# A two-layer transformer block: the second layer's mixtures of experts in two halves of the tokens

### What does this kernel compute?

```python
def _L1_ffn_ref(x, router_w, router_bias, gate_w, up_w, down_w, sgate_w, sup_w, sdown_w):
    logits = flat.astype(jnp.float32) @ router_w.T + router_bias
    scores = jax.nn.softmax(logits, axis=-1)
    topk_scores, topk_idx = jax.lax.top_k(scores, TOPK)
    topk_scores = topk_scores / jnp.clip(topk_scores.sum(axis=-1, keepdims=True), 1e-12, None)
    h = jax.nn.silu(jnp.einsum('nd,ehd->neh', flat, gate_w)) * jnp.einsum('nd,ehd->neh', flat, up_w)
    expert_out = jnp.einsum('neh,edh->ned', h, down_w)
    sel = jnp.take_along_axis(expert_out, topk_idx[:, :, None], axis=1)
    out = (sel * topk_scores.astype(flat.dtype)[:, :, None]).sum(axis=1)
    out = out + jax.nn.silu(flat @ sgate_w.T) * (flat @ sup_w.T) @ sdown_w.T
x = x + 0.5 * _L1_ffn_ref(_layernorm(x, axis=-1), ...)
x = x + _L1_attn_ref(_layernorm(x, axis=-1), L1_attn_Wqkv, L1_attn_Wo)
x = x + 0.5 * _L1_ffn_ref(_layernorm(x, axis=-1), ...)
```

### What does the change do?

The tokens of a second-layer mixture are treated as two halves of 1024. Each half has its own padded list of 64 tiles (128 in all, 32 groups), its own DRAM tensor of input rows by slot and its own tensor of results. Rows of xn are scattered from SBUF to their slots by indirect DMA: those of the first half in the dispatch phase, those of the second at the start of the expert phase. The inverse and the gathers of inputs are gone from these mixtures, and so is the store of xn to `xn_rows`. The expert phase loads each group from the slots' tensor. When the 16 groups of the first half are stored, GpSimd gathers the first half's 32 result tiles within the expert phase; the combine gathers the other 32, without a ring, with one semaphore for each token tile. The slots are filled with zeros once, in the first attention's score phase (16 stores of 8 tiles). `v_all`, `attn_tok` and `got` share one region of SBUF. The first layer's mixtures keep the old path.

```diff
+            blank = sc.sb("blank", [P, BLANK, D])
+            blank_set, blanked = sc.sem("blank_set"), sc.sem("blanked")
...
+            if blanks is not None:
+                pool.memset(blank[:, :, :], 0.0).then_inc(blank_set, 1)
+                pool.wait_ge(blank_set, 1)
+                for x_slots in blanks:
+                    for part in x_slots.rearrange("(j i p) d -> j p i d", i=BLANK, p=P):
+                        pool.dma_start(part, blank[:, :, :]).then_inc(blanked, 16)
...
-    def __init__(self, sc, ms, place, weight, y_dram, x_sb):
-        self.RING = 16
-        self.K, self.place, self.weight, self.y_dram, self.x_sb = ms.K, place, weight, y_dram, x_sb
-        self.got = sc.sb("got", [P, self.RING, D])
-        self.row_in = [sc.sem(f"row_in{i}") for i in range(self.RING)]
+    def __init__(self, sc, ms, place, weight, y_dram, x_sb, got):
+        self.K, self.place, self.weight, self.y_dram, self.x_sb, self.got = ms.K, place, weight, y_dram, x_sb, got
+        self.parts = ms.PARTS
+        self.HELD = N // P // ms.PARTS * ms.K if ms.PARTS > 1 else 0
+        self.row_in = [sc.sem(f"row_in{t}") for t in range(NT)]
         self.added = sc.sem("added")
     def rows(self, c):
@@ -649,24 +662,27 @@
     def pool(self, pool, c):
         for n, t, k in self.rows(c):
-            if n >= self.RING:
-
-                pool.wait_ge(self.added, n - self.RING + 1)
-            pool.indirect_dma_start(self.got[:, n % self.RING, :], None, self.y_dram,
-                                    bass.IndirectOffsetOnAxis(ap=self.place[:, k, t:t + 1], axis=0))\
-                .then_inc(self.row_in[n % self.RING], 16)
+            if n >= self.HELD:
+                gather_row(pool, self, n, t, k).then_inc(self.row_in[t], 16)
     def dve(self, dve, c):
         for n, t, k in self.rows(c):
-            dve.wait_ge(self.row_in[n % self.RING], 16 * (n // self.RING + 1))
+            if n >= self.HELD and k == 0:
+                dve.wait_ge(self.row_in[t], 16 * self.K)
             if k:
                 dve.wait_ge(self.added, n)
             w = self.weight[:, t, k:k + 1] if self.K > 1 else 0.5
-            dve.scalar_tensor_tensor(self.x_sb[:, t, :], self.got[:, n % self.RING, :], w, self.x_sb[:, t, :],
+            dve.scalar_tensor_tensor(self.x_sb[:, t, :], self.got[:, n, :], w, self.x_sb[:, t, :],
                                      ALU.mult, ALU.add).then_inc(self.added, 1)
     def wait_x(self, eng, c):
         eng.wait_ge(self.added, 4 * (c + 1) * self.K)
+
+
+def gather_row(pool, c, n, t, k):
+
+    return pool.indirect_dma_start(c.got[:, n, :], None, c.y_dram[n * c.parts // (NT * c.K)],
+                                   bass.IndirectOffsetOnAxis(ap=c.place[:, k, t:t + 1], axis=0))
...
-        most = (N * top + experts * (P - 1)) // P
-        self.TILES = -(-most // 4) * 4
+        self.PARTS = 2 if top > 1 else 1
+        most = (N * top // self.PARTS + experts * (P - 1)) // P
+        self.PART_TILES = -(-most // 4) * 4
+        self.TILES = self.PART_TILES * self.PARTS
...
+            if PARTS == 1:
+                sp.dma_start(xn_dram.rearrange("(t p) d -> p t d", p=P), xn[:, :, :]).then_inc(xn_out, 16)
...
+            if PARTS > 1:
+                dve.tensor_copy(steps_f[:, 0:E], tiles_i[:, 0:E])
+                then(dve.tensor_copy(steps_f[:, E:], tiles_i[:, E:]))
+                then(dve.tensor_scalar(steps_f[:, E:E + 1], steps_f[:, E:E + 1], float(ms.PART_TILES), None, ALU.add))
+            adds = steps_f if PARTS > 1 else tiles_f
...
+class Slots:
+
+
+    def __init__(self, sc, ms, xn, place, x_slots):
+        self.ms, self.xn, self.place, self.x_slots = ms, xn, place, x_slots
+        self.x_in = [sc.sb(f"x_in{i}", [P, 4, D]) for i in range(4)]
+        self.scattered = [sc.sem(f"scattered{i}") for i in range(ms.PARTS)]
+        self.brought = [sc.sem(f"brought{i}") for i in range(4)]
+
+    def scatter(self, pool, part):
+        for t in range(part * NT // self.ms.PARTS, (part + 1) * NT // self.ms.PARTS):
+            for k in range(self.ms.K):
+                pool.indirect_dma_start(self.x_slots[part], bass.IndirectOffsetOnAxis(ap=self.place[:, k, t:t + 1], axis=0),
+                                        self.xn[:, t, :], None).then_inc(self.scattered[part], 16)
+
+    def bring(self, sp, g, t_done):
+        part, first = g * 4 // self.ms.PART_TILES, g * 4 % self.ms.PART_TILES == 0
+        if first:
+            sp.wait_ge(self.scattered[part], 16 * self.ms.K * NT // self.ms.PARTS)
+        if g >= 4:
+            sp.wait_ge(t_done, g - 3)
+        at = (g * 4 - part * self.ms.PART_TILES) * P
+        sp.dma_start(self.x_in[g % 4][:, :, :], self.x_slots[part][at:at + BANK, :].rearrange("(i p) d -> p i d", p=P))\
+          .then_inc(self.brought[g % 4], 16)
+
+    def wait(self, eng, slot, uses):
+        eng.wait_ge(self.brought[slot], uses * 16 + 16)
...
+            if slots:
+                slots.scatter(pool, 0)
+                return
...
-                        inverse.pe(pe, 2 * (n - 1), 2 * n)
...
-                inverse.dve(dve, 2 * n, 2 * n + 2)
...
-            gathers.units(pool, first_units, ms.TILES // gathers.unit, t_done)
+            for part in range(1, ms.PARTS):
+                slots.scatter(pool, part)
+
+            for par in range(2):
+                pool.wait_ge(stored[par], 16 * (ms.PART_TILES // 8))
+            for n in range(combine.HELD):
+                gather_row(pool, combine, n, n // ms.K, n % ms.K).then_inc(held, 16)
+            pool.wait_ge(held, 16 * combine.HELD)
...
-                v_all = s2.sb("v_all", [P, NT, sh.R])
+                by_token = lambda at: region[:, at:at + NT * sh.RH, :].rearrange("p (t a) d -> p t (a d)", a=sh.RH)
+                v_all = by_token(32 if n == 0 else 64)
```

More of the change, by code:

```diff
@@ L27 @@
 NC4 = N // BANK
+BLANK = 8
 EPS = 1e-5
@@ L169, in dve, with scores_phase @@
                                       ALU.mult, ALU.mult))
-def scores_phase(nc, prefix, sh, parts_q, parts_k, max_dram, v_all, attn_tok, ident, ident_h, exp_scale):
+def scores_phase(nc, prefix, sh, parts_q, parts_k, max_dram, v_all, attn_tok, ident, ident_h, exp_scale,
+                 blanks=None):
     H, HD, G, W, U, STEPS, CH = sh.H, sh.HD, sh.G, sh.W, sh.U, sh.STEPS, sh.CH
@@ L365, in _ @@
             run_rounds(pool, one)
+            if blanks is not None:
+                pool.wait_ge(blanked, 16 * (L1_MOE.TILES // BLANK))
         @block.tensor
@@ L1101, in routing_phase @@
         inv = sc.sb("inv", [P, NT])
+        PARTS, PT = ms.PARTS, NT // ms.PARTS
+        SEGS = PARTS * E
         first = sc.sb("first", [P, E, NT])
@@ L1104, in routing_phase @@
         count = sc.sb("count", [P, E, NT])
[L1105 to L1110, removed]
+        ones_e = sc.sb("ones_e", [P, SEGS])
+        count_i = sc.sb("count_i", [P, SEGS], I32)
+        tiles_i = sc.sb("tiles_i", [P, SEGS], I32)
+        tiles_f = sc.sb("tiles_f", [P, SEGS])
+        tile_end = sc.sb("tile_end", [P, SEGS])
+        start = sc.sb("start", [P, SEGS])
         rank = sc.sb("rank", [P, NT, E])
@@ L1113, in routing_phase @@
         place_f = sc.sb("place_f", [P, K, NT])
-        le = sc.sb("le", [P, E])
+        le = sc.sb("le", [P, SEGS])
         of_tile = sc.sb("of_tile", [P, 1])
+        wrap = sc.sb("wrap", [P, 1])
+        steps_f = sc.sb("steps_f", [P, SEGS])
         ps_b = sc.ps("ps_b", [P, NT, E])
@@ L1130, in _ @@
         def _(sp):
-            sp.dma_start(xn_dram.rearrange("(t p) d -> p t d", p=P), xn[:, :, :]).then_inc(xn_out, 16)
+            if PARTS == 1:
+                sp.dma_start(xn_dram.rearrange("(t p) d -> p t d", p=P), xn[:, :, :]).then_inc(xn_out, 16)
             if sync_start:
@@ L1135, in _ @@
             arrivals.wait(sp, f"{ms.name}_shared", "L0_attention", "L1_attention", "L1_router")
-            sp.wait_ge(xn_out, 16)
+            if PARTS == 1:
+                sp.wait_ge(xn_out, 16)
         @block.gpsimd
@@ L1146, in _ @@
             pool.wait_ge(consts, 1)
+            for part in range(1, PARTS):
+                pool.memset(ones_e[:, part * E:part * E + 1], 0.0)
+                pool.memset(first[:, :, part * PT:part * PT + 1], 0.0)
             pool.memset(first[:, :, 0:1], 0.0).then_inc(consts, 1)
@@ L1216, in _ @@
                                         count[:, :, :].rearrange("p e t -> p (e t)"), 0.0, ALU.mult, ALU.add))
-            then(dve.tensor_scalar(count_i[:, :], upto[:, :, NT - 1], float(P - 1), None, ALU.add))
+            then(dve.tensor_scalar(count_i[:, :].rearrange("p (h e) -> p e h", h=PARTS),
+                                   upto[:, :, :].rearrange("p e (h t) -> p e h t", h=PARTS)[:, :, :, PT - 1],
+                                   float(P - 1), None, ALU.add))
             then(dve.tensor_scalar(tiles_i[:, :], count_i[:, :], P.bit_length() - 1, None, ALU.logical_shift_right))
@@ L1219, in _ @@
             then(dve.tensor_copy(tiles_f[:, :], tiles_i[:, :]))
```

(84 more changed lines are left out.)

### What does the profiler show before the change?

One profiled execution on the slowest core, in us unless ns is written; L12 is line 12 of the kernel. 1 busy time (PEld: TensorE's weight loads), 2 busy tenths in 40 slices (PEclk: granted clock), 3 DMA queues, 4 the chain that ended last, 5 costly groups with the idle time before them and its releaser, 6 DMA issues. The chain is left out here.

```text
span 2299.2 us, 35505 instructions
## 1 busy us (share of the span) xinstructions
PE 1780.1 (77%) x10196; PEld 786.8 (34%) x10196; DVE 1447.6 (63%) x2554; ACT 1107.0 (48%) x2198; POOL 424.2 (18%) x488
## 2 busy tenths in 40 slices
PE   3977999999999587378613599999999998567730
PEld 3952222222222487248611022222222222335630
DVE  5446666666661444756345989999999994474422
ACT  1532355555566243114201078888888888412310
POOL 1231000000000022147464200000000000017736
PEclk9987799999999798598856599999999999788965
DMA  4123011100100111315632110110101010004642
GB/s 179 34 53 96 28 29 29 28 14 14 28 14 1 40 31 32 139 28 173 121 99 62 21 32 17 26 23 20 29 17 29 21 23 2 19 6 117 149 87 63
DMA packets 87563, 113.39 MB, mean 49 GB/s; under 512 B 16609, under 2 KB 67041, under 8 KB 86706
## 3 DMA queue, kind: packets, MB, share of 16 engines
q1 hardware_dynamic: 74674, 86.12, 12.7%
q0 software_dynamic: 12800, 26.24, 6.3%
HBM read 72.26 MB, written 27.46 MB: 43 GB/s over the span
## 5 line engine op out<-in xcount | busy, mean ns | idle before, releaser
L534 DVE TENSOR_REDUCE a2s_half_max<-a2s_ps_m 128x1 f32<-128x1024 f32 x512 | 597.0, 1218 | 33.5 <-PE a2s_ps_m L382 29.3
L504 ACT ACTIVATE a2s_probs<-a2s_ps_s 128x512 f32<-128x512 f32 x1024 | 534.7, 603 | 169.3 <-PE a2s_ps_s L406 168.3
L534 DVE TENSOR_REDUCE a1s_half_max<-a1s_ps_m 128x1 f32<-128x1024 f32 x256 | 311.5, 1224 | 166.1 <-PE a1s_ps_m L382 165.3
L504 ACT ACTIVATE a1s_probs<-a1s_ps_s 128x512 f32<-128x512 f32 x512 | 294.6, 597 | 249.3 <-PE a1s_ps_s L406 241.0
L406 PE MATMUL a2s_ps_s<-a2s_sq,a2s_sk 64*128 64x512 f16 x1024 | 298.3, 387 | 19.7 <-ACT a2s_probs L504 18.2
L419 PE MATMUL a1s_ps_o<-a1s_probs,a1s_vh 128*64 128x512 f32 x1024 | 277.8, 621 | 0.4 <-ACT a1s_o_sb L510 0.2
L419 PE MATMUL a2s_ps_o<-a2s_probs,a2s_vh 128*32 128x512 f32 x2048 | 274.6, 608 | 0.8 <-ACT a2s_probs L504 0.7
L382 PE MATMUL a2s_ps_m<-a2s_mk,a2s_mq 64*128 64x512 f16 x1024 | 211.7, 402 | 56.8 <-DVE a2s_half_max L534 34.9
L406 PE MATMUL a1s_ps_s<-a1s_sq,a1s_sk 98*128 98x512 f16 x512 | 192.3, 388 | 3.7 <-ACT a1s_probs L504 3.7
L406 PEld LDWEIGHTS a2s_ps_s<-a2s_sq,a2s_sk 64*128 64x128 f16 x1024 | 74.8, 93 | 321.5 <-ACT a2s_probs L504 291.1
L382 PE MATMUL a1s_ps_m<-a1s_mk,a1s_mq 96*128 96x512 f16 x512 | 170.4, 418 | 14.8 <-DMA a1s_mk<-parts_k 8.2
(11 more groups left out here) (488 smaller groups left out, 2285.1 us busy)
## 6 DMA issues: line engine op xcount, KB each, us to landing
all_experts<-in_L_experts SPq DMA_DIRECT2D x1, 6144.0 KB, 20.4
m3g_x_in<-m3g_x_places SPq DMA_DIRECT2D x24, 256.0 KB
y_by_expert<-m3e_y SPq DMA_DIRECT2D x24, 256.0 KB, 3.2
m4g_x_in<-m4g_x_places SPq DMA_DIRECT2D x24, 256.0 KB, 3.2
y_by_expert<-m4e_y SPq DMA_DIRECT2D x24, 256.0 KB
all_experts<-in_L_w SPq DMA_DIRECT2D x1, 4104.0 KB
xn_rows<-all_xn SPq DMA_DIRECT2D x4, 1024.0 KB, 5.1
a2s_mq<-parts_q SPq DMA_DIRECT2D x128, 32.0 KB
```

Source lines behind the costliest of these rows:

```text
L504: act.activation(probs[:, q % SLOTS, :], ps_s[:, q % SBANKS, :], ACT.Exp, scale=scale).then_inc(exp_done, 1)
L534: dve.reduce_max(half_max[:, of, c // 2, c % 2:c % 2 + 1], ps_m[:, slot, :], AX.X).then_inc(m_used, 1)
```

### How fast was the old version?

| | before |
|---|---|
| median of 3 runs | 2301.63 us (2300.85 to 2302.19) |
| the profiled execution's own time | 2301.09 us |
| its span | 2299.2 us |
| PE / DVE / ACT / POOL busy | 77% / 63% / 48% / 18% of the span |
| DMA, mean over the span | 49 GB/s |
| HBM read, written | 72.26 MB, 27.46 MB |

### What happened to the run time?

The edit saved 5.6% of the run time.

The changed kernel takes 2172.66 us (median of 4 runs, 2171.26 to 2174.13) against 2301.24 us (4 runs): ratio 0.9442, 95% interval 0.9426 to 0.9459. That is 128.6 us less, and outside the predicted range on the fast side. The profiled execution's span is 2169.5 us.

A forecast was written before the change was run, and what follows sets the result against it. It took GpSimd's issue of indirect transfers as the bound: 2 x 16, less 2 x 4, less 2 for routing, plus 39 and 30, 91 us off. It predicted 2206 us, range 2180 to 2242.

The forecast's parts named there:

- The sign: Whole kernel: faster by over 0.2% at chance 0.95, within 0.2% at 0.02, slower at 0.03.
- the main mechanism: Both changed mixtures: bound by GpSimd issuing indirect transfers, a row gather every 1.25 us.
- the combine ahead of the second attention: Combine after m3: vector engine has adds, norm and rotation, some 55 us, so only about 30 us off.
- the two dispatch phases: Dispatch in each mixture: about 53 us, set by TensorE's work plus a start, so 16 us off each.
- the charge on the expert phases: Expert phase in each mixture: 4 us added for second half's scatters and denser DMA; 2 to 4 us lost.
- Combines: End of each mixture: 32 gathers remain; 39 us off after m4, about 30 off after m3.
- the start: Dispatch: an unsized addition to TensorE's work (49.6 us, 5 of them the inverse), giving about 53 us.
- the padding gathers of row 0: Gathers of padding slots, all of row 0 in the old kernel: give a few us back.
- Routing and blank stores: Routing's extra vector operations: 2 us lost in all; blank stores beside first attention's loads: may cost a few.
- The strongest way to slower: Expert phases: 512-byte rows saturate DMA, 6.5 us a group, 219 us more over 64 groups, end about 2430 us.

### Why was the prediction wrong?

The kernel became 128.6 us faster. The terms of the prediction add up to 91 us, and its stated 2206 us is 95 below the kernel before, with a range of 2180 to 2242. The sign and the main mechanism were right, and three terms were mis-sized, all in the same direction: the combine ahead of the second attention, the two dispatch phases, and the charge on the expert phases. The main cause of the outcome is that GpSimd's indirect transfers, each some 1.25 us of issue, came off the path by lying beside the other half's work. With only the first half's result gathers put back behind the experts the kernel took 2252.4 us, 79.7 more. With only the second half's scatters put back ahead of the experts it took 2250.7 us, 78.0 more. With no halves at all, but scatters in place of the inverse and the input gathers, it took 2279.6 us. So the halves are worth 106.9 us of the 128.6, after paying for 8 more groups of tiles in each mixture (2 x 8 x 3.05 = 49 us), and scattering by itself about 20.

Point by point:

- Combines. I took 32 gathers of 1.25 us, 39 us, off the end of the kernel: right (the stretch after the last store went from 89.9 to 50.8 us). For the combine ahead of the second attention I said "only about 30 off", because the vector engine would bound it: 37.6 were measured. The engine does bound it now (it waits 3.7 us for gathered rows, before 41.5). I gave it some 55 us, and 30 off then implies an old length of about 85, little more than the 79.6 us of gathers. I left out what followed the last addition, which started at 1237.2 before, the last product of the rotation at 1253.3. From the first gather to that product were 98.2 us; from the first addition to it are now 60.7. Mis-sized by 7.6 us.
- Dispatch. I said that the tensor engine's work, 44.6 us without the inverse, plus a start would set about 53 us where the phase had taken 70, and called that 16 off in each mixture (it is 17). That work was right: TensorE is busy 44.4 us now, and it does set the end. But 22.3 and 23.7 us came off, because the phase is now 47 us long and not 53. The step that failed is the start. The wait ahead of the first matmul (8.7 us before, 8.3 after) lies in front of the stretch that was 70 us long, so it must not be counted in the new one; inside it TensorE idles only 2.6 us. Mis-sized by 6 to 8 us in each mixture, 14 in all.
- Experts. I took each expert phase to become 4 us longer, because the second half's scatters would come late and the DMA would be denser (my own figures, 95.5 + 4 against 96.9, gave 2.6). Neither happened. In m4 the last scatter was issued at 2052.0 and the second half's first load at 2055.8, while its transposes were due at about 2063 (16 groups of 3.05 us after 2014.5), and from 2034 on TensorE ran 182 matmul records in each 20 us with the DMA at up to 221 GB/s. The phases came out 4.5 and 2.9 us shorter, 15 in all from my figure. The step that failed is the charge for late scatters and dense DMA, which measured nothing; a group took 3.05 us where I had 3.08, and the rest lies ahead of the first store (8.1 and 9.5 us, before 10.8 and 10.2), which I hadn't priced.
- What starved TensorE before. I put its 35.9 us of waiting in the last mixture down to GpSimd's issue, and said only that the padding gathers of row 0 "give a few back". In the kernel before, spreading those reads over 128 rows took 19.9 us off the whole kernel (2280.0 us) and brought TensorE's wait from 35.9 to 27.2 us in the last mixture. The changed kernel issues no gather for a padding slot, so it has none of this. This doesn't change my sum, which compared the observed length of the old phase with a computed new one. With scatters but no halves the time between m4's first and last result store fell by 27.1 us, from 96.9 to 69.8, while dispatch grew by 17; spreading the padding reads alone took 10.9 of the 96.9, so over a third of those 27 us is what the padding cost; that the rest is the pace of issue is argued, not shown.
- Routing and blank stores. I charged 2 us for the routing's extra operations, and everything outside the two mixtures' dispatch, expert and combine stretches, routing included, took 0.4 us more. I allowed a few us for 8 MB of zeros beside the first attention's loads: the first attention's first and last exponentials lie 503.7 us apart before (251.4 to 755.1) and 502.7 after (250.0 to 752.7). No cost. With these, the misses of 7.6, 14, 15.4 and 1.6 us bring the 91 to the 129.7 us between the two spans.
- The strongest way to slower, a DMA saturated by 512-byte rows so that a group takes 6.5 us, was far off: a group took 3.05 us, and the DMA share was 0.79 at most in a stretch of 20 us. Only in the first 4 us of m4's expert phase, when the first groups are loaded, was it 0.98, at 296 GB/s. No run shows the 6.5 us.

The Trainium skill, page "DMA: Bandwidth & Descriptors", section "Anatomy of one DMA — SWDGE (gpsimd) path", puts a fixed cost of about 2.0 us on each transfer issued by GpSimd, most of it completion and not setup. The trace is somewhat above it for ordinary rows: 2.5 us at the median from issue to landing of the 64 result gathers at the end of the kernel before, 2.4 at the least. It also shows which of two times counts here: the gathers start every 1.25 us, half the time that one takes to land, so their completions overlap and the pace of issue is what remains.

### What carries over to other kernels?

When one engine issues transfers at a fixed pace in the stages where it bounds, and idles in those between, splitting the data in two so that one half's transfers lie beside the other half's arithmetic can pay even if it costs a third more arithmetic: price it as transfers moved times pace, less added groups times group time, and check that each engine's hidden run fits (here 32 transfers, 41 us, beside 16 groups, 49 us). Measure a phase from the same operation on both sides, not from a window's edge, since a start-up wait on the wrong side of it was worth some 6 us in each mixture here. And look at what padding reads.

### What did the runs show of the hardware?

Gathers whose rows all have the same source address are slow. With 4096 padding slots in each mixture reading one 512-byte row, the DMA engines were busy 89% of a stretch for 91 GB/s, and the copy of the last group started 11.6 us after the last gather's issue; with the rows spread over 128 addresses it was 53% for 158 GB/s and 2.4 us, and the kernel took 19.9 us less. The experiment also changed the rows of real tokens numbered below 128, a small part. Why the memory is slow on one row isn't shown. An indirect scatter to DRAM costs GpSimd about what a gather does (1.28 against 1.26 us of issue for 128 rows of 512 bytes), and two streams of 512-byte rows with scatters beside them ran at 221 GB/s while TensorE kept the 182 matmul records in 20 us of a stretch without waits. Starving TensorE cost some of its clock too: between the first and last result store of m4 the granted clock was 0.91 in the kernel before, and 0.98 with the padding reads spread.
